# A transformer layer on 8 cores: loads of x one tile sooner, a second normalization under the attention, ScalarE's eviction of the output projection, the residual at the end

## The diff under test

The order on TensorE, and the tile of x at which each load is issued: `XLOADS[j]` lists the loads issued at tile j.

```diff
     slots = []
-    for b in range(3):
+    slots += [(first[1][0], s) for s in range(4)]
+    for b in (1, 2):
         slots += [(first[u][b], s) for u in (0, 1) for s in (1, 3)]
...
-    for i in range(4):
-        yield ("T", i)
     for p, (u, b) in enumerate(PERIODS):
         for s in range(4):
+            if p == 0:
+                yield ("T", s)
             yield ("E", 4 * p + s)
...
+XLOADS = {j: [i for i in range(32) if XPREV[i] is not None and XPREV[i] - 1 == j] for j in range(-1, 32)}
...
-            for i in range(4):
+            for i in [0, 1, 2, 3] + XLOADS[-1]:
                 load_x(i)
...
-                if what == "T" and i < 16:
-                    sy.wait_ge(sem("s_xn"), i + 1)
-                    sy.dma_start(xn_h[i * 128:(i + 1) * 128, :], xnb[:, i % 2, :]).then_inc(sem(f"xn_st{i % 2}"), 16)
-                if what == "T" and i + 4 < 16:
-                    load_x(i + 4)
-                elif what == "T" and 14 <= i and i + 2 < 32:
-                    load_x(i + 2)
+                if what == "T":
+                    for w in XLOADS[i]:
+                        load_x(w)
...
-                    t.wait_ge(sem("s_tp"), 2 * (4 * b + 4))
+                    t.wait_ge(sem("s_tp"), 2 * (4 * b + (s4 + 1 if kind == "V" else 4)))
...
                     sc.wait_ge(sem("t_tp"), 2 * (i - 1))
-                    if i - 2 < 16:
-                        sc.wait_ge(sem(f"xn_st{i % 2}"), 16 * ((i - 2) // 2 + 1))
```

```diff
             def load_p(m):
-                if m >= 2:
-                    sy.wait_ge(sem("v_prep"), m - 1)
-                sy.dma_start(xp[:, m % 2, :], xn_h[m * 128:(m + 1) * 128, :]).then_inc(sem(f"p_ld{m % 2}"), 16)
+
+                if m >= 1:
+                    sy.wait_ge(sem("v_hb"), m)
+                sy.dma_start(hf32[:], xs[m * 128:(m + 1) * 128, :]).then_inc(sem("p_ld"), 16)
...
                 if part == 0:
-                    v.wait_ge(sem(f"p_ld{k}"), 16 * (m // 2 + 1))
-                    stats(x, k)
-                    mark(v.scalar_tensor_tensor(stt[:, k, 7:8], stt[:, k, 0:1], -1.0, stt[:, k, 4:5],
+                    v.wait_ge(sem("p_ld"), 16 * (m + 1))
+                    mine()
+                    mark(v.tensor_scalar(xp[:], hf32[:], stt[:, m, 4:5], stt[:, m, 5:6], ALU.mult, ALU.add))
+                    mine()
+                    stats(xp, m % 2, w)
+                    mark(v.scalar_tensor_tensor(stt[:, w, 5:6], stt[:, w, 0:1], -1.0, stt[:, w, 4:5],
                                                 ALU.mult, ALU.mult))
```

```diff
+                et = wu * 4 + e4
+                if n % 16 == 0:
+                    sc.wait_ge(sem("v_boe"), wu + 1)
+                sc.wait_ge(sem("t_c"), n + 1)
+                if n >= 8:
+                    sc.wait_ge(sem(f"ac_st{n % 8}"), 16 * (n // 8))
+                sc.activation(acs[:, n % 8, :], bk(n % 6), AF.Identity, bias=boe[:, et:et + 1]).then_inc(sem("s_c"), 1)
...
-            for n in range(64):
-                wu, tb, e4 = n // 16, (n // 4) % 4, n % 4
-                et = wu * 4 + e4
-                if n % 16 == 0:
-                    v.wait_ge(sem("t_bv"), wu + 1)
-                    v.tensor_tensor(boe[:, wu * 4:wu * 4 + 4], psum[:, 6 + wu % 2, 0:4], bo_s[:, wu * 4:wu * 4 + 4],
-                                    ALU.add).then_inc(sem("v_boe"), 1)
-                    v.wait_ge(sem("v_boe"), wu + 1)
-                v.wait_ge(sem("t_c"), n + 1)
-                v.wait_ge(sem(f"xt_ld{n % 4}"), 16 * (n // 4 + 1))
-                if n >= 8:
-                    v.wait_ge(sem(f"ac_st{n % 8}"), 16 * (n // 8))
-                v.scalar_tensor_tensor(acs[:, n % 8, :], bk(n % 6), boe[:, et:et + 1], xtt[:, n % 4, :],
-                                       ALU.add, ALU.add).then_inc(sem("v_c"), 1)
-                if n % 4 == 3 and n // 4 < NC_:
+            for wu in range(4):
+                v.wait_ge(sem("t_bv"), wu + 1)
+                v.tensor_tensor(boe[:, wu * 4:wu * 4 + 4], psum[:, 6 + wu % 2, 0:4], bo_s[:, wu * 4:wu * 4 + 4],
+                                ALU.add).then_inc(sem("v_boe"), 1)
+                for _ in range(NC_ // 4):
                     quant(c)
                     c += 1
```

```diff
+                    g.dma_start(ob[:, r % 3, :], xT[et, :, tok]).then_inc(sem(f"xo_ld{r % 3}"), 16)
...
             def epilogue(r):
+
+                v.wait_ge(sem(f"ac_ld{r % 2}"), 16 * (r // 2 + 1))
+                v.wait_ge(sem(f"xo_ld{r % 3}"), 16 * (r // 3 + 1))
+                mark(v.tensor_tensor(ob[:, r % 3, :], ob[:, r % 3, :], acl[:, r % 2, :], ALU.add))
                 v.wait_ge(sem("s_e2"), r + 1)
...
-                v.tensor_tensor(ob[:, r % 2, :], fo[:], acl[:, r % 2, :], ALU.add).then_inc(sem("v_out"), 1)
+                v.tensor_tensor(ob[:, r % 3, :], fo[:], ob[:, r % 3, :], ALU.add).then_inc(sem("v_out"), 1)
```

More of the change, by code:

```diff
@@ L170, in build @@
     v_h = dtmp("v_h", [H, 128, 32 * VW], BF16)
-    xn_h = dtmp("xn_h", [T, E], BF16)
     xnT_h = dtmp("xnT_h", [KT, 128, T], BF16)
@@ L202, in build @@
     bst = const("bst", [128, 2, 4, 6], F32)
-    stt = const("stt", [128, 2, 16], F32)
+    stt = const("stt", [128, 18, 7], F32)
     qam = const("qam", [128, 64], F32)
@@ L240, in build @@
     an = at("an", [128, 2, 4, D], BF16, 113)
-    xp = at("xp", [128, 2, E], BF16, 116)
+    xp = at("xp", [128, E], BF16, 116)
     hb = at("hb", [128, E], BF16, 124)
@@ L248, in build @@
     qout2 = at("qout2", [128, 32, 128], BF16, 152)
-    xtt = at("xtt", [128, 4, 512], F32, 168)
     acs = at("acs", [128, 8, 512], F32, 80)
@@ L261, in build @@
     fo = at("fo", [128, 512], BF16, 196)
-    ob = at("ob", [128, 2, 512], F32, 198)
+    ob = at("ob", [128, 3, 512], F32, 198)
     psum = nc.alloc_psum_tensor("psum", [128, 8, 512], F32)
@@ L276, in at_part, with ln_slot @@
         return psum[:, 4 + 2 * s:6 + 2 * s, 384:512].bitcast(BF16)
+    def ln_slot(i):
+        return i if i < 16 else 16 + i % 2
     def tp_half(n):
@@ L419, in _ @@
                 after_q(c)
-            g.wait_ge(sem("v_c"), 64)
+            g.wait_ge(sem("s_c"), 64)
             for r in range(64 + 1):
@@ L433, in _ @@
                     g.dma_start(acl[:, r % 2, :], acc_h[et, :, tok]).then_inc(sem(f"ac_ld{r % 2}"), 16)
+                    if r >= 3:
+                        g.wait_ge(sem(f"o_st{r % 3}"), 16 * (r // 3))
+                    g.dma_start(ob[:, r % 3, :], xT[et, :, tok]).then_inc(sem(f"xo_ld{r % 3}"), 16)
                 if r >= 1:
@@ L437, in _ @@
                     g.dma_start(outT[q % 16, :, (q // 16) * 512:(q // 16 + 1) * 512],
-                                ob[:, q % 2, :]).then_inc(sem(f"o_st{q % 2}"), 16)
-            for p in range(2):
-                g.wait_ge(sem(f"o_st{p}"), 16 * 32)
+                                ob[:, q % 3, :]).then_inc(sem(f"o_st{q % 3}"), 16)
+            for p in range(3):
+                g.wait_ge(sem(f"o_st{p}"), 16 * len(range(p, 64, 3)))
         @blk.sync
@@ L490, in load_head0 @@
                 sy.wait_ge(sem("s_tp"), 64)
-                sy.wait_ge(sem("xn_st0"), 16 * 8)
-                sy.wait_ge(sem("xn_st1"), 16 * 8)
                 load_head(0)
-            for i in range(4):
+            for i in [0, 1, 2, 3] + XLOADS[-1]:
                 load_x(i)
@@ L529, in load_p @@
             def load_p(m):
-                if m >= 2:
-                    sy.wait_ge(sem("v_prep"), m - 1)
-                sy.dma_start(xp[:, m % 2, :], xn_h[m * 128:(m + 1) * 128, :]).then_inc(sem(f"p_ld{m % 2}"), 16)
+                if m >= 1:
+                    sy.wait_ge(sem("v_hb"), m)
+                sy.dma_start(hf32[:], xs[m * 128:(m + 1) * 128, :]).then_inc(sem("p_ld"), 16)
             load_p(0)
-            load_p(1)
             sy.dma_start(lnw[:], lnw_t).then_inc(sem("c_lnw"), 16)
@@ L543, in _ @@
                     c += 1
+                if gq % 4 == 2 and gq // 4 + 1 < 16:
+                    load_p(gq // 4 + 1)
                 if gq % 4 == 3:
@@ L547, in _ @@
                     sy.dma_start(xlq_h[m * 128:(m + 1) * 128, :], xq[:]).then_inc(sem("xlq_st"), 16)
-                    if m + 2 < 16:
-                        load_p(m + 2)
             assert c == QB
             def load_xlt(tb, kt):
-                if kt == 0 and tb == 1:
-                    sy.wait_ge(sem("v_c"), 64)
-                elif kt == 0 and tb >= 2:
+                if kt == 0 and tb >= 2:
                     sy.wait_ge(sem("t_f"), 64 * (tb - 1))
@@ L578, in load_w2 @@
                              w2q[et, :, a * 4096:(a + 1) * 4096]).then_inc(sem(f"w2_ld{m % 4}"), 16)
-            def load_xt(n):
-                wu, tb, e4 = n // 16, (n // 4) % 4, n % 4
[L582 to L585, removed]
             sy.wait_ge(sem("t_p"), 1024)
             sy.wait_ge(sem("v_av"), 64)
-            for n in range(64):
[L590 to L598, removed]
+            sy.wait_ge(sem("xlq_st"), 16 * 16)
+            for kt in range(KT):
+                load_xlt(0, kt)
```

(48 more changed lines are left out.)

## The computation

```python
def _L0_attn_ref(x, Wq, bq, Wk, bk, Wv, bv, Wo, bo):      # 16 heads of 128
    q = heads(x @ Wq.T + bq); k = heads(x @ Wk.T + bk); v = heads(x @ Wv.T + bv)
    q = q * cos + rotate_half(q) * sin
    k = k * cos + rotate_half(k) * sin
    attn = jax.nn.softmax(jnp.einsum('bhqd,bhkd->bhqk', q, k) * scale, axis=-1)
    out = jnp.einsum('bhqk,bhkd->bhqd', attn, v)
    return out.transpose(0, 2, 1, 3).reshape(B, S, E) @ Wo.T + bo

def _L0_ffn_ref(inputs, ln_w, ln_b, W1, b1, W2, b2):      # 2048 -> 8192 -> 2048
    x = residual = bf16_round(inputs)
    h = mx_layernorm(x, ln_w, ln_b)
    h = mx_gelu(mx_linear(h, W1, b1))      # mx_linear quantizes both operands,
    h = mx_linear(h, W2, b2)               # 32 values of the contraction to a scale
    return bf16_round(residual + h)

def reference(...):
    xn = _layernorm(x, axis=-1)
    return x + _L0_attn_ref(xn, ...) + _L0_ffn_ref(xn, ...)
```

## Baseline

| | before |
|---|---|
| time, median of 3 runs | 4841.3 us (4505.58 to 4888.83) |
| the profiled execution | 4488.6 us, span 4487.1 us |
| TensorE matmuls busy | 4225.9 us (94%) |
| VectorE busy | 2585.6 us (58%) |
| ScalarE busy | 1726.8 us (38%) |
| HBM read, written | 635.94 MB, 168.04 MB |

### One profiled run, no edit

The page is one execution under the profiler, slowest core; times in us unless marked ns, Lnnn a source line. Parts: engine busy times, 40 slices in busy tenths (PEclk is TensorE's granted clock), DMA queues, the critical chain, the costliest instruction groups (busy, mean ns, idle before and its releaser), DMA issues.

```text
span 4487.1 us, 70561 instructions; the slowest of 8 cores (4450.5 to 4487.1 us)
## 1 busy us (share of the span) xinstructions
PE 4225.9 (94%) x25792; PEld 2143.0 (48%) x25792; DVE 2585.6 (58%) x3152; ACT 1726.8 (38%) x1900; POOL 431.0 (10%) x547
## 2 busy tenths in 40 slices
PE   5987999699996999999999889999999999999998
PEld 3433444344344666666666334444444444444443
DVE  4466888587877787887886668864004400440040
ACT  4323112311116999999996003330033003300300
POOL 1121333021300000000000000001100110011010
PEclk9998999899998999999999999999999999999999
DMA  9634554656375444343344999767645765566564
GB/s 233 159 103 137 156 146 110 175 141 166 108 193 174 147 143 136 116 152 142 124 146 114 229 267 296 234 217 213 207 146 170 201 196 155 170 194 185 168 199 147
DMA packets 238685, 764.50 MB, mean 170 GB/s; under 512 B 55200, under 2 KB 104432, under 8 KB 193040
## 3 DMA queue, kind: packets, MB, share of 16 engines
q1 hardware_dynamic: 151936, 558.16, 39.2%
q0 software_dynamic: 34960, 142.83, 14.2%
q10 hardware_dynamic: 51456, 58.99, 4.1%
HBM read 635.94 MB, written 168.04 MB: 179 GB/s over the span
## 4 chain that ended last, share of the span: by engine, by line
PE 59%; ACT 18%; DMA 8%; DVE 8%; issue 4%; SPq 1%; ACTq 0%; DVEq 0%; another core or an unknown queue 0%; POOL 0%; POOLq 0%
PE psum L788 20%; PE psum L772 19%; ACT pt L888 17%; PE psum L659 10%; PE psum L656 4%; PE psum L740 3%; DVE qam L995 2%; DMA qin<-w1h 2%; DMA xtt<-xT 2%; PE psum L684 2%; DVE qin L1006 2%; DMA xb_a<-xs 1%; PE psum L700 1%; DMA xn_h<-xnb 1%; DMA w1t<-w1q 1%
## 5 line engine op out<-in xcount | busy, mean ns | idle before, releaser
L888 ACT ACTIVATE pt<-psum,cneg 128x1024 bf16<-128x1024 f32 x1024 | 1039.1, 1117 | 38.9 <-PE psum L684 36.2
L788 PE MATMUL psum<-g,w2t 128*128 128x512 bf16 x4096 | 884.7, 379 | 0.0
L788 PEld LDWEIGHTS psum<-g,w2t 128*128 128x128 bf16 x4096 | 400.8, 98 | 483.3
L914 ACT ACTIVATE g<-psum,b_s 128x512 bf16<-128x512 f32 x256 | 176.3, 690 | 837.5 <-PE psum L772 555.9
L995 DVE TENSOR_REDUCE qam<-qin 128x64 f32<-128x2048 f32 x128 | 469.3, 3666 | 37.8 <-DMA qin<-w1h 20.7
L772 PE MATMUL psum<-xlt_a,w1t 128*128 128x512 bf16 x2048 | 443.0, 379 | 1.7 <-DMA w1t<-w1q 1.6
L772 PE MATMUL psum<-xlt_b,w1t 128*128 128x512 bf16 x2048 | 442.8, 379 | 0.5 <-DMA w1t<-w1q 0.5
L1214 DVE TENSOR_TENSOR fo<-xft,h 128x512 bf16<-128x512 bf16 x64 | 27.2, 424 | 592.4 <-ACT h L933 592.4
L933 ACT ACTIVATE h<-psum,b_s 128x512 bf16<-128x512 f32 x64 | 44.1, 689 | 835.6 <-PE psum L788 835.6
L659 PE MATMUL psum<-xnt,w_a 128*128 128x512 bf16 x1536 | 336.3, 379 | 0.0
L700 PEld LDWEIGHTS psum<-vh_a,pt 128*128 128x128 bf16 x4096 | 275.4, 98 | 126.6 <-issue 10.6
(11 more groups left out here) (125 smaller groups left out, 4038.8 us busy)
## 6 DMA issues: line engine op xcount, KB each, us to landing
w1t<-w1q SPq DMA_DIRECT2D x256, 512.0 KB, 3.8
w2t<-w2q SPq DMA_DIRECT2D x128, 1024.0 KB, 6.2
qin<-w1h SPq DMA_DIRECT2D x64, 1024.0 KB, 9.5
qin<-w2h SPq DMA_DIRECT2D x34, 1024.0 KB, 6.8
w1q<-qout SPq DMA_DIRECT2D x64, 512.0 KB
qin<-w2h POOLq DMA_DIRECT2D x30, 1024.0 KB, 11.2
v_h<-stage ACTq DMA_DIRECT2D x32, 520.0 KB, 11.1
k_t<-stage ACTq DMA_DIRECT2D x32, 512.0 KB, 3.5
```

The costliest lines, as they stand in the source:

```text
L788: mm = t.matmul(bk(RING[n % 8]), w2t[:, m % 4, k, :], gsl[GSLOT[(tb, a)]][:, k, :], start=(a == 0 and k == 0), stop=(a == 1 and k == 31))
L888: sc.activation(pt[:, gp % 6, :], psum[:, 2 * (gp % 2):2 * (gp % 2) + 2, :].rearrange("p a b -> p (a b)"), AF.Exp, bias=cneg[:, h:h + 1], ...
L914: sc.activation(g1[:, pr, f % 2, :], bk(RING[n % 8]), AF.Identity, bias=b1_s[:, ot:ot + 1]).then_inc(sem("s_e1"), 1)
```

## Timing with the edit

The kernel now needs 1.5% less time.

The changed kernel took 4531.82 us in the median of four runs (4424.67 to 4806.48), the kernel before 4673.44 us (4501.85 to 4888.83). Their ratio is 0.9845, with a 95% interval from 0.9813 to 0.9878. So the change is worth some 70 us, under the 2% that the forecast held more likely than not, and the sum had 104.

A forecast was written before the change was run, and what follows sets the result against it. TensorE was taken to bound the kernel (4225.9 of 4487.1 us), so only its waits could fall. 20 + 45 + 45 - 6, about 104 us, from 4505.6 gave 4400 us, 8 times in 10 between 4345 and 4455.

The forecast's parts named there:

- the sum: Whole kernel: 20 + 45 + 45 - 6, about 104 us saved, from 4505.6 us to 4400 us.
- The output projection: Output projection: ScalarE, idle there, takes over VectorE's eviction without the residual load; 45 us saved, the wait and some clock.
- The rival named in the forecast: Four weight quantizations ahead of each bias sum, with the attention's extra pass, hold up ScalarE and TensorE: 4530 us; no chance given.
- The start: Kernel start: two stores of normalized rows dropped, first value products follow the first transposed tile; 20 us saved.
- Later tiles of x: Between 320 and 400 us and later: loading x one tile ahead hides most waits for normalized tiles; 45 us saved.
- One tile of lead hides most of this: At 320 to 400 us, loading x a tile early hides most of TensorE's idle time; part of the 45 us booked.
- Given back: Attention start: VectorE's chain loads a tile twice as large and has one more pass; 6 us more.
- The residual in the epilogue: Last stage: adding the residual there lies beside engines that have room; no time booked.

## Review

### Why the forecast had the direction right and the sum too large

**The base.** The forecast went from 4505.6 us, the lowest of the three times before, to 4400 us, with 4455 us as its upper end, and gave 0.58 to a gain of over 2%. The runs that compare with that base took 4424.67 and 4437.6 us, inside the range, but the gain is 1.55%: the sum of 104 us was half as large again as the 70 us measured. The median of all four runs, 4531.82 us, lies above the range, which was drawn around the lowest time alone.

**Main cause.** The change saves some 70 us (ratio 0.9845, 0.9813 to 0.9878), by two things. The products for V follow the first tiles at once, and tiles of x come sooner, so that the attention starts 37 us earlier (1340 to 1303 us, mean of the eight cores). And ScalarE takes out the projection's sums without waiting for x, so that this stage falls from 267 to 242 us. In the kernel before, VectorE took them out, and on core 1 it waited for x's tiles (total us, times, longest us):

```profile
DVE acs L1175 <- DMA xtt<-xT: 75.2, 27, 18.3
```

With the projection's half undone, and plain loads in place of the transposing ones, the kernel still gains: 4457.8 and 4449.7 us, 0.9878 (0.9808 to 0.9948). With both halves and the same plain loads it takes 41 us less than that.

**The output projection, 45 us booked, 25 measured in the mean and 9 on core 4, the slowest: the step that failed.** The forecast had ScalarE, idle there, take over the eviction without the load of x, and put what the other transfers of the stage would then do at nothing. The mechanism was right. On cores 0, 2, 5 and 7 the stage fell to 227 or 228 us, 34 to 40 us less, with TensorE waiting for nothing. What was overlooked stands in the diff: with the loads of x gone, SyncE issues the sixteen transposing loads of the FFN's first input in a burst, where they had been spread. On core 0 their issue took 30.77 us, on core 4 109.48 us. There a store of a sum landed after 18.3 us in the median, against 6.7 us on core 0, VectorE waited 71.1 us for chunks of weights, against 22.0 us, and ScalarE 64.1 us for stores and 70.0 us for bias sums; the stage fell by 9 us only. On core 6 a late weight block of the projection, 14.2 us of TensorE's time, cost more than late evictions (0.9 us). With plain loads of as many bytes in the same burst the stage took 227 or 228 us, in two further kernels with plain loads on all eight cores, and the kernel 4411.2 and 4413.3 us (0.9786, 0.9717 to 0.9854), some 19 us less. So the transposing loads are what kept the stage long on the other cores; whether it is the transposition or their small packets isn't shown. The kernel before, where they are spread, gains 8 us in this stage by the same replacement, the changed kernel 14 us in the mean. That the burst makes them cost more fits this, but spreading them in the changed kernel itself wasn't run.

The Trainium skill says, in "DMA: Bandwidth & Descriptors", section "Queues, rings and completion order", that each DMA engine goes round the queues that have work, a packet at a time. The landing times agree so far, since stores in ScalarE's queue were slowed (18.3 against 6.7 us) on the core whose SyncE queue held transposes for longer; the alternation itself is shown by no run here.

**The rival named in the forecast,** four quantizations in a row ahead of each bias sum, isn't the cause by itself. With plain loads they still stood in a row, and ScalarE waited 21.5 us in all for bias sums on core 4, 16.8 us of it in one wait. Where transposes made their chunks late, they passed it on (70.0 us).

**The start, 20 us booked for two dropped stores, 9 measured** (first K product from 186 to 177 us). The two stores that held the normalizations back are gone, but the first weight block took 32.50 us to land beside the first tiles of x and the second weight block, much as before (34.7 us), and TensorE waited 18.8 us for it on core 1. The first product there went from 45.7 to 36.6 us, and could not start ahead of its weights. The forecast saw the DMA share of 0.97, and discounted too little for it.

**Later tiles of x, 45 us booked, 28 measured.** On core 1 the waits for normalized tiles fell from 34.6 to 16.7 us at 320 to 420 us and from 38.7 to 19.0 us at 700 to 900 us. "One tile of lead hides most of this" held for half, as the lead does not shorten a load of x. In the kernel before, one on core 1 was (start us, us, what)

```profile
321.35 18.26 DMA xb_a<-xs
```

and after the change the load in the same stretch still took 19.31 us. Three edits to remove the rest were run, each with plain loads in place of the transposing ones: the loads issued by ScalarE, a weight block held back, a quantization moved. The waits of 300 to 430 us stayed at 12 to 23 us. A place in SyncE's queue is thus not most of what is left (14.6 us without it against 17.3 us in the changed kernel, mean of cores 0 to 3), and the quantization has 2 or 3 us of it. That all the transfers of that stretch together make the loads late fits the held-back weight block, which sped one load up and slowed another, but it isn't shown.

**Given back, 6 us booked for the second normalization at the start of the attention, about 2 measured.** The attention is about as long as before (1077 and 1079 us), and TensorE's wait near its start is 30.5 us on core 4 in both kernels. The second normalization fits beside the exponentials. The residual in the epilogue, booked at nothing, costs next to nothing: the FFN takes 1772 and 1774 us.

### What to carry to other kernels

When a transfer is taken out of an engine's program, look at what stood between those transfers: they may have been pacing others, and what moves up into a burst can cost much of what was won: in the projection here 40 of 49 us on core 4, which took 276 us before, 268 us with the burst of transposes, and 228 us with the same burst of plain loads. A gain that shows on some cores and not on others was here a matter of transfers, so compare a fast core with a slow one in the same trace before touching the arithmetic. Where the DMA share is near 1 (0.97 in the first 60 us here), a wait that is removed can come back as the next transfer's wait: book what the transfers leave, not the wait.

### What was not expected of the hardware

Sixteen transposing loads of 128 KB, issued at the same place of the same program, took 30.77 us to issue on one core and 109.48 us on another, at a DMA share of 0.86 and 240 GB/s over the projection on the first and of 1.02 and 195 GB/s on the second. So the DMA engines were busier while they moved less. The queue that carries the transposes shows it, over 33 us from 2387 us on core 0 and over 110 us from 2398 us on core 4 (packets, MB, share of 16 engines):

```profile
q1 hardware_dynamic: 8128, 1.97, 47.9%
```

```profile
q1 hardware_dynamic: 7829, 1.89, 45.7%
```

As many packets took a like share of a stretch more than three times as long; by these rows a packet held an engine some 31 ns on core 0 and 103 ns on core 4, an estimate.

In the other run of the changed kernel that is compared, core 0 was the slowest (4423.1 us) and core 4 was not (4400.6 us), which speaks against its belonging to a core; the stages of that run weren't recorded. In the profiled execution one core of each of the pairs 0/1, 2/3, 4/5 and 6/7 had the long stage. In that other run the spans within these pairs differ by 19 to 40 us, against 13 to 18 us in the two compared runs with plain loads. Whether the two cores of a pair hinder each other is not shown, and what decides it is open.
